# Window attention and row attention in one kernel: the value projection in two row tiles, and a new order of moves and exponentials on ScalarE

## The diff under test

The tiles of the values get the batch as their outer axis. Each 128-partition product of the value projection becomes two products of 64 partitions, one for each batch, with the 64 x 64 block of the weights, and each batch writes its own PSUM bank: those of the transposed scores for chunk 0, those of the scores for all others. TensorE computes the values of chunk i + 2 after the first half of the weighted values instead of before it. ScalarE takes the first exponentials between the queries and the first key move, and the second key move stands behind the output move. VectorE adds the residual of chunk i - 1 ahead of the first normalization of chunk i. The banks in which the input is transposed at the start change too.

```diff
--- before.py
+++ after.py
@@ -140,7 +140,7 @@
 
         q_t = [sb(f"q_t{u}", [P, 2, WP, Q]) for u in range(2)]
         k_bd = [sb(f"k_bd{u}", [P, 2, WP, HEADS, Q]) for u in range(2)]
-        v_bd = [sb(f"v_bd{u}", [P, WP, 2, HEADS, 2, DS]) for u in range(V_BUFS)]
+        v_bd = [sb(f"v_bd{u}", [P, 2, WP, HEADS, 2, DS]) for u in range(V_BUFS)]
         scores_s = [sb(f"scores_s{u}", [P, 2, NW, Q]) for u in range(2)]
         row_max = [sb(f"row_max{u}", [P, 2, NW]) for u in range(2)]
         probs_t = [sb(f"probs_t{u}", [P, 2, WP, P]) for u in range(2)]
@@ -162,7 +162,7 @@
         s_bank = ps("s_bank", [P, 2, 512])
         pt_bank = ps("pt_bank", [P, 2, 512])
         o0_bank = ps("o0_bank", [P, 512])[:, :]
-        v_bank, ot_bank, proj_bank = s_bank[:, 0], o1_bank, pt_bank
+        ot_bank, proj_bank = o1_bank, pt_bank
         o_bank = (o0_bank, o1_bank)
         xt_bank = (pt_bank[:, 0], pt_bank[:, 1], o0_bank, o1_bank)
 
@@ -171,10 +171,11 @@
 
         def x_bank(i):
 
-            return xt_bank[i % 4] if i < ROWS else xt_bank[i % 2] if i < CHUNKS - LOADS else o0_bank
-
-        def values_bank(i):
-            return (o0_bank, o1_bank)[i] if i < 2 else v_bank
+            return xt_bank[i % 4] if i < CHUNKS - LOADS else o0_bank
+
+        def values_banks(i):
+
+            return pt_bank[:, :, 0:HT] if i == 0 else s_bank[:, :, 0:HT]
 
         zeroed = sem("zeroed")
         table_in = sem("table_in")
@@ -412,14 +413,16 @@
                 last.then_inc(s_done, 1)
 
             def values(i):
+
                 if i == 0:
-                    pe.wait_ge(xt_moved, ROWS - 1)
-                elif i == 1:
-                    pe.wait_ge(xt_moved, ROWS)
+                    pe.wait_ge(xt_moved, ROWS + 2)
                 else:
-                    pe.wait_ge(s_moved, 2 * (i - 1) + 1)
+                    pe.wait_ge(s_moved, 2 * i)
                 for t in range(WP):
-                    last = pe.matmul(values_bank(i)[:, t * P:(t + 1) * P], xn[i % 2][:, t * P:(t + 1) * P], w_v, start=True, stop=True)
+                    for b in range(2):
+                        rows = slice(b * C, (b + 1) * C)
+                        last = pe.matmul(values_banks(i)[:, b, t * C:(t + 1) * C], xn[i % 2][rows, t * P:(t + 1) * P],
+                                         w_v[rows, rows], start=True, stop=True)
                 last.then_inc(v_done, 1)
 
             def transpose_scores(i, half):
@@ -427,7 +430,7 @@
                 if i >= 2:
                     pe.wait_ge(x1_done, X1_PARTS * (i - 1))
                 else:
-                    pe.wait_ge(xt_moved, CHUNKS - LOADS)
+                    pe.wait_ge(v_moved, 2)
                 for n in range(2 * HEADS):
                     last = pe.transpose(pt_bank[:, half, n * P:(n + 1) * P],
                                         scores_s[i % 2][:, half, 2 * n:2 * n + 2].rearrange("p w2 k -> p (w2 k)"), ident[:, :])
@@ -444,7 +447,7 @@
                         for t2 in range(2):
                             last = pe.matmul(by_window[t2 * Q:(t2 + 1) * Q, :, b, h],
                                              probs_t[i % 2][:, half, t2 * HEADS + h, b * Q:(b + 1) * Q],
-                                             v_bd[i % V_BUFS][:, 2 * half + t2, b, h], start=True, stop=True)
+                                             v_bd[i % V_BUFS][:, b, 2 * half + t2, h], start=True, stop=True)
                 last.then_inc(pv_done, 1)
 
             def transpose_o(i):
@@ -476,7 +479,6 @@
             values(0)
             values(1)
             for i in (ROWS + 2, ROWS + 3):
-                pe.wait_ge(xt_moved, i - 1)
                 transpose_x(i)
             pe.wait_ge(params_out, PARAMS_OUT)
             for i in range(CHUNKS - 2):
@@ -485,7 +487,7 @@
                     if i:
                         pe.wait_ge(o_ready, 2 * i - 1)
                     else:
-                        pe.wait_ge(v_moved, 2)
+                        pe.wait_ge(xt_moved, ROWS + 3)
                     transpose_x(CHUNKS - LOADS + i)
                 transpose_scores(i, 0)
                 scores(i + 1)
@@ -495,12 +497,12 @@
                 transpose_scores(i, 1)
                 if i:
                     transpose_o(i - 1)
-                values(i + 2)
                 if i < LOADS:
                     pe.wait_ge(xt_moved, CHUNKS - LOADS + i + 1)
                 if i in (GN_X, GN_X1):
                     pe.wait_ge(gn_step, GN_STEPS * (1 if i == GN_X else 2) + 4)
                 weigh_values(i, 0)
+                values(i + 2)
                 if i:
                     pe.wait_ge(exp_done, 2 * i + 2)
                     project(i - 1)
@@ -625,20 +627,21 @@
             act.wait_ge(heads_set, HEADS * P // D)
             act.wait_ge(scaled, 2)
 
-            def move_qk(i):
+            def move_q(i):
                 act.wait_ge(qk_done, i + 1)
                 act.activation(q_t[i % 2][:].rearrange("p b w q -> p b (w q)"), qk_bank[:, :, 0:HT], ACT.Identity,
                                bias=bias_qs[:, :], scale=SCALE).then_inc(q_moved, 1)
-                for h in range(HEADS):
-                    act.activation(k_bd[i % 2][:, :, :, h], qk_bank[:, :, HT:T].rearrange("p b (w k) -> p b w k", k=Q), ACT.Identity,
-                                   bias=bias_k_bd[:, h:h + 1], scale=head_mask[:, h:h + 1]).then_inc(k_moved, 1)
+
+            def move_k(i, h):
+                act.activation(k_bd[i % 2][:, :, :, h], qk_bank[:, :, HT:T].rearrange("p b (w k) -> p b w k", k=Q), ACT.Identity,
+                               bias=bias_k_bd[:, h:h + 1], scale=head_mask[:, h:h + 1]).then_inc(k_moved, 1)
 
             def move_values(i):
                 act.wait_ge(v_done, i + 1)
                 for w2 in range(2):
                     half = slice(w2 * HALF, (w2 + 1) * HALF)
-                    act.activation(v_bd[i % V_BUFS][half].rearrange("p t b h w d -> p (t b h) w d")[:, :, w2, 0:D],
-                                   values_bank(i)[half, :].rearrange("p (n d) -> p n d", d=D),
+                    act.activation(v_bd[i % V_BUFS][half].rearrange("p b t h w d -> p b (t h) w d")[:, :, :, w2, 0:D],
+                                   values_banks(i)[half].rearrange("p b (n d) -> p b n d", d=D),
                                    ACT.Identity).then_inc(v_moved, 1)
 
             def exponentials(i, half):
@@ -653,21 +656,27 @@
                                bias=bias_v).then_inc(ot_moved, 1)
 
             move_x(ROWS)
-            move_qk(0)
+            move_q(0)
+            for h in range(HEADS):
+                move_k(0, h)
             move_x(ROWS + 1)
-            move_qk(1)
+            move_q(1)
+            for h in range(HEADS):
+                move_k(1, h)
             move_values(0)
             move_values(1)
             move_x(ROWS + 2)
             move_x(ROWS + 3)
             for i in range(CHUNKS - 2):
-                move_qk(i + 2)
+                move_q(i + 2)
+                exponentials(i, 0)
                 if i < LOADS:
                     move_x(CHUNKS - LOADS + i)
-                exponentials(i, 0)
+                move_k(i + 2, 0)
                 exponentials(i, 1)
                 if i:
                     move_o(i - 1)
+                move_k(i + 2, 1)
                 if i in (GN_X, GN_X1):
                     act.preload_act_table(ACT.Sqrt)
                     group_root(*((0, 1) if i == GN_X else (1, 0)))
@@ -765,7 +774,7 @@
             dve.wait_ge(v_cleared, V_BUFS)
             for u in range(V_BUFS):
                 for w2 in range(2):
-                    part = v_bd[u][w2 * HALF:(w2 + 1) * HALF].rearrange("p t b h w d -> p (t b h) w d")
+                    part = v_bd[u][w2 * HALF:(w2 + 1) * HALF].rearrange("p b t h w d -> p (b t h) w d")
                     dve.memset(part[:, :, w2, D:DS], 1.0).then_inc(ones_set, 1)
             x_statistics(ROWS - 1)
 
@@ -907,9 +916,9 @@
                 find_max(i + 1, 1)
                 if i < LOADS:
                     x_statistics(CHUNKS - LOADS + i)
+                if i:
+                    add_residual(i - 1)
                 normalize_o(i, 0)
-                if i:
-                    add_residual(i - 1)
                 if i == GN_X1 - 1:
                     dve.wait_ge(batch_set, 1)
                     dve.tensor_reduce(batch_mask[:, :], batch_sel[:], AX_X, ALU.add).then_inc(f_bias_made, 1)
```

More of the change, by code:

```diff
@@ L909, in _ @@
                     x_statistics(CHUNKS - LOADS + i)
-                normalize_o(i, 0)
                 if i:
                     add_residual(i - 1)
+                normalize_o(i, 0)
                 if i == GN_X1 - 1:
```

## The computation

```python
x = x + shifted_window_attention(_gn(x), W_qkv, b_qkv, rel_pos, W_out, b_out)
x = x + row_attention(_gn(x), Wf, bf, Wg, bg, Wh, bh)

# _gn: group normalization, 32 groups over (H, W, C/32)
# shifted_window_attention: windows of 8x8 tokens, shift 4, 2 heads of 32
qkv = xw @ W_qkv + b_qkv
sim = einsum('bwphc,bwqhc->hbwpq', q, k) * scale + rel_pos[:, ri, rj]
sim = where(mask, -inf, sim)
out = einsum('bwpq,bwqc->bwpc', softmax(sim), v) @ W_out + b_out
# row_attention: every image row of 64 tokens for itself
out = einsum('bhij,bhjo->bhio', sigmoid(f @ g^T), x @ Wh + bh)
```

## Where the time went without the edit

| What | Value |
|---|---|
| time, median of 3 runs | 209.55 us (208.84 to 209.56) |
| profiled execution, its own time | 209.74 us |
| its span in the trace | 208.0 us |
| TensorE matmul busy | 183.3 us (88%) |
| TensorE weight load busy | 145.9 us (70%) |
| VectorE busy | 151.7 us (73%) |
| ScalarE busy | 147.6 us (71%) |
| GpSimd busy | 74.9 us (36%) |
| share of the chain that ended last | TensorE 64%, VectorE 15%, ScalarE 11% |
| L633, ScalarE, one move of keys (x32) | mean 775 ns |
| L640, ScalarE, one move of values (x28) | mean 602 ns |
| L647, ScalarE, one exponential (x32) | mean 609 ns |
| L846, VectorE, one part of the residual (x48) | mean 389 ns |
| TensorE clock granted, 36 to 140 us of the span | 1.00 of full |

### Profiler output for the unedited kernel

One profiled execution on the slowest core, in us unless ns is written; L12 is line 12 of the kernel. 1 busy time (PEld: TensorE's weight loads), 2 busy tenths in 40 slices (PEclk: granted clock), 3 DMA queues, 4 the chain that ended last, 5 costly groups with the idle time before them and its releaser, 6 DMA issues.

```text
span 208.0 us, 6245 instructions
## 1 busy us (share of the span) xinstructions
PE 183.3 (88%) x2584; PEld 145.9 (70%) x2584; DVE 151.7 (73%) x359; ACT 147.6 (71%) x253; POOL 74.9 (36%) x126
## 2 busy tenths in 40 slices
PE   1655967999999899999999988879899999999991
PEld 1444655788777677877778757657788888888870
DVE  0599864767899679777797989857975775766641
ACT  2430469796669966876668796685978878878780
POOL 8999509344653465445664333300000000000000
PEclk9965599999999999999999999999999999999999
DMA  6787910000000000000000000000132323323224
GB/s 136 142 173 177 204 41 2 3 2 3 3 3 0 3 3 0 5 3 0 3 3 0 3 3 0 3 0 3 32 73 64 92 50 78 78 52 90 64 51 105
DMA packets 35453, 9.12 MB, mean 44 GB/s; under 512 B 35345, under 2 KB 35409, under 8 KB 35425
## 3 DMA queue, kind: packets, MB, share of 16 engines
q1 hardware_dynamic: 34624, 8.61, 18.4%
q0 software_dynamic: 800, 0.11, 0.6%
HBM read 4.52 MB, written 4.19 MB: 42 GB/s over the span
## 4 chain that ended last, share of the span: by engine, by line
PE 64%; DVE 15%; ACT 11%; SPq 3%; issue 2%; DMA 1%; POOL 1%; POOLq 0%; DVEq 0%
PE s_bank L410 7%; PE o_bank L555 7%; PE pt_bank L432 7%; PE qk_bank L522 6%; PE s_bank L531 6%; PE o_bank L445 6%; PE qk_bank L392 6%; PE s_bank L422 5%; PE o_bank L541 3%; DVE score_bias L758 3%; PE pt_bank L466 3%; PE o_bank L456 2%; ACT v_bd L640 2%; DVE image L846 2%; SPq L262 2%
## 5 line engine op out<-in xcount | busy, mean ns | idle before, releaser
L337 POOL TENSOR_TENSOR scores_s<-scores_s,row_max 128x512 f32<-128x512 f32 x32 | 32.7, 1042 | 49.4 <-DVE row_max L827 49.4
L924 DVE TENSOR_TENSOR h_bd<-qk_bank,bias_h 64x512 f32<-64x512 f32 x32 | 22.0, 689 | 16.4 <-PE qk_bank L522 15.9
L822 DVE TENSOR_TENSOR scores_s<-s_bank,score_bias 128x512 f32<-128x512 f32 x32 | 20.6, 685 | 16.5 <-PE s_bank L410 16.4
L630 ACT ACTIVATE q_t<-qk_bank,bias_qs 128x512 f32<-128x512 f32 x16 | 11.0, 688 | 20.6 <-PE qk_bank L392 20.6
L331 POOL TENSOR_SCALAR xn<-image,rstd,shift 128x32 f32<-128x32 f32 (+1 forms) x42 | 19.7, 481 | 9.4 <-PE o_bank L422 7.8
L633 ACT ACTIVATE k_bd<-qk_bank,bias_k_bd,head_mask 128x512 f32<-128x512 f32 x32 | 23.0, 775 | 0.0
L432 PE MATMUL pt_bank<-ident,scores_s 128*128 128x128 f32 x128 | 20.6, 284 | 2.7 <-ACT image L614 1.2
L445 PEld LDWEIGHTS o_bank<-v_bd,probs_t 128*64 128x64 f32 x512 | 17.7, 137 | 7.4 <-issue 5.0
L445 PE MATMUL o_bank<-v_bd,probs_t 128*64 128x66 f32 x512 | 21.6, 227 | 0.0
L647 ACT ACTIVATE probs_t<-pt_bank 128x512 f32<-128x512 f32 x32 | 17.9, 609 | 4.9 <-PE pt_bank L432 4.8
L410 PE MATMUL s_bank<-k_bd,q_t 64*64 64x128 f32 x512 | 17.7, 275 | 3.1 <-ACT k_bd L633 1.6
(11 more groups left out here) (110 smaller groups left out, 347.4 us busy)
## 6 DMA issues: line engine op xcount, KB each, us to landing
x_in<-in_x_dram SPq DMA_DIRECT2D x28, 128.0 KB, 3.0
out_dram<-y_out SPq DMA_DIRECT2D x28, 128.0 KB, 2.2
x_in<-in_x_dram SPq DMA_DIRECT2D x8, 64.0 KB, 2.3
out_dram<-y_out SPq DMA_DIRECT2D x8, 64.0 KB, 1.9
rel_run<-in_L_conv_rel_pos_dram SPq DMA_DIRECT2D x4, 28.2 KB
bias_qkv<-in_L_conv_b_qkv_dram POOLq DMA_DIRECT2D x6, 0.2 KB, 2.4
w_qkv_bd<-in_L_conv_W_qkv_dram SPq DMA_DIRECT2D x2, 48.0 KB, 2.1
bias_fg<-in_L_conv_bf_dram POOLq DMA_DIRECT2D x4, 0.0 KB, 2.7
```

The source lines that it names most:

```text
L337: pool.tensor_tensor(p, p, row_max[i % 2][:, half].unsqueeze(2).to_broadcast([P, NW, Q]), ALU.subtract).then_inc(s_shifted, 1)
L822: dve.tensor_tensor(scores_s[i % 2][:, half].rearrange("p w k -> p (w k)"), s_bank[:, half], bias, ALU.add).then_inc(s_moved, 1)
L924: dve.tensor_tensor(h_bd[i % 2][half].rearrange("j s p b q c -> j (s p b) q c")[:, :, q], h_bank[half, :].rearrange("p (n c) -> p n c", c= ...
```

## On the chip

New time over old: 1.0137, so slower.

| What | Before | After |
|---|---|---|
| time, median of 4 runs | 209.24 us (208.84 to 209.56) | 212.38 us (212.26 to 212.51) |
| profiled execution, its own time | 209.74 us | 212.51 us |
| its span in the trace | 208.0 us | 210.7 us |
| TensorE matmul busy | 183.3 us | 184.0 us |
| TensorE weight load busy | 145.9 us | 145.3 us |

The ratio of the times is 1.0137, with a 95% interval of 1.0107 to 1.0168: slower by 1.4%, or 3.1 us. The busy times hardly moved; the loss is in the order of the work and shows only along the chain.

What follows compares the result with a forecast made beforehand. TensorE was taken to bound the repeating part, end to end in each 6.44 us chunk, with ScalarE carrying the chain at the two statistics chunks. 1.1 + 1.4 + 0.6 − 0.5 = +2.6 us gave 212.1 us, range 206.4 to 213.3.

Steps and rivals of the forecast that it cites:

- its two largest terms: Second key move ahead of the table loads at two statistics chunks, +1.4 us; longer value projection over 14 chunks, +1.1 us.
- The row tiles do not make the value projection faster: Value projection on TensorE: 8 pairs of 128-column loads at 0.11 us, plus a start, about 1.03 us instead of 0.95.
- the start of a separately tiled group: Value projection on TensorE: 0.18 us on top of 0.88 us of loads, taken from the weighting of the values.
- 0.08 us more in each of 14 chunks: Value projection on TensorE: about 1.03 us instead of 0.95 in every chunk, +1.1 us in all.
- The early exponentials end no wait in the repeating part: ScalarE in the repeating chunks: taking the first exponentials earlier removes no wait; no time was entered in the sum.
- The key move at the two statistics steps: ScalarE at two chunks with group statistics: second key move delays table loads by about 0.7 us each, +1.4 us.
- The residual ahead of the first normalization: VectorE, chunk before the second statistics: the residual waits for the projection where normalization had filled that wait, +0.6 us.
- What a start without bank waits saves: Start of the kernel: no waits for banks there, estimated to take 0.5 us off the time.

## Review

### Why the prediction was right in size, and where its steps missed

The prediction was 212.1 us with a range of 206.4 to 213.3, and slower at 0.61; 212.38 us was measured. The mechanisms of its two largest terms held; several terms were mis-sized and partly offset each other, so that the sum came out this close is in part luck. Measured from the first scores to the last result on VectorE, where both traces can be compared, the kernel lost 2.85 us.

**The row tiles do not make the value projection faster: right.** The prediction said that halved streaming would not help because each of twice as many loads still has 128 columns, and put the group at 1.03 us. It takes 1.04 us instead of 0.95. With 64-column loads the values and the projection behind them fell from 1.63 to 1.05 us; with half the streamed columns the group stayed at 1.01. Two loads of 128 columns for two row tiles run side by side, and eight such pairs, 0.11 us apart, make 0.88 us of the group. The Trainium skill, page "TensorE: Matmul & The Clock Gate", section "LDWEIGHTS (loading the stationary operand)", has the time of a load go by its columns and not by its rows; an estimate by that page's formula is 107 ns for 128 columns. The traces agree, with 0.97 us for eight pairs, of which the last record is 0.19.

**Why the group is longer than before: size right, cause half right.** The prediction charged 0.18 us for the start of a separately tiled group, and laid it to the row tiles. With full-width products in the new place the same group took 1.09 us. So the cost comes from the place: behind the first weighting of the values, between a 128*64 and a 64*64 group, both kinds of value projection pay a start, whereas before it followed transposes that used the whole array in the same way. The row tiles are 0.05 us faster than full-width products there, which leaves 0.09 us net. The Trainium skill, page "TensorEngine Tiling (Array Packing)", section "Key Properties", says that a change of tiling mode drains TensorE; the new place has one such change more in each chunk, and the 0.14 us between 0.95 and 1.09 for unchanged products agrees with that.

**"0.08 us more in each of 14 chunks": the count missed.** Two of the 14 groups, at 66.34 and 120.89 us, run beside ScalarE's chain over the table loads and cost nothing, and the first one took 1.11 us where it had taken 1.16. The other eleven lost 0.04 to 0.10 us each, about 0.9 us together and not 1.1. The new place may be hard to undo: with a bank for each batch the projection must wait until both halves of the scores' banks have been read, which in the kernel before ended at 105.22 us while the projection started at 104.88. In the old place the row tiles would thus wait an estimated 0.3 us in each chunk; no run tried it.

**"The early exponentials end no wait in the repeating part": this step missed.** It read the waits of the kernel before, where that is so. But TensorE's new place for the values brings the weighting forward, and with ScalarE's old order it waits for the exponentials: with ScalarE's and VectorE's old orders put back and the row tiles kept, the chunk grew from 6.53 to 6.64 us and the kernel took 212.65 us, no less than with the new orders. With the key move or the residual put back alone the chunk stayed at 6.53, so the 0.11 us belongs to the exponentials. They are needed to pay for the new place. The sum did not suffer, because the changed kernel has them early.

**The key move at the two statistics steps, +1.4 us: right.** The prediction saw that the second key move now stands ahead of the two table loads that the chain waits for. The chain from the statistics to the next scores grew by 0.67 us twice, and with that one key move put back it was 6.38 us both times, 1.3 us less in all. The time of that kernel, 211.09 us, agrees but mixes two groups of executions.

**The residual ahead of the first normalization, +0.6 us in the chunk before the second statistics: near there, but incomplete.** It costs 0.45 us there. The prediction overlooked that in the first chunks the transpose of the input writes the bank that this normalization reads. There it cost another 0.54 us up to the first statistics. Less 0.30 us that it saves behind the second table loads this makes about 0.7 us, by the trace of the kernel with the residual alone put back.

**What a start without bank waits saves, 0.5 us: mis-sized.** From the first scores to the second scores, the stretch that the new banks of the start can shorten, it is 36.11 - 27.94 = 8.17 us instead of 36.52 - 28.24 = 8.28, so 0.11 us. The saving was not tried by itself. Another 0.3 us ahead of the first scores belongs to one execution and not to the change.

**The main cause**, then: the change bought nothing on the engine that bounds the repeating part, since the loads of the stationary operand fill the time that halved streaming freed, and its reorderings each put work in front of something that the chain waits for: 1.34 us for a key move ahead of two table loads, about 0.9 us for a value projection in a place where it needs its own start, and about 0.7 us for a residual ahead of a normalization. Less the 0.1 us of the start this is 2.8 us, against the 2.85 us between the traces. The key move and the residual were each shown by putting them back alone; that TensorE's order makes the 0.9 us rests on full-width products in the new place, which took 1.09 us and not 0.95.

### What to carry to other kernels

Before a product is split into row tiles, compare the loads and not only the streaming: here the stationary operand had 128 columns and the moving one 64, the loads set the pace, and splitting doubled their number. Count also how often neighbouring groups differ in their tiles: here the new place cost a group 0.14 us and the row tiles gave 0.05 back. Count only the groups that lie on the chain. A reordering that looks idle in the repeating part must be read at the irregular steps (statistics, table loads, extra transposes), where another engine carries the chain; and orders of several engines are one change together, so that undoing one half may gain nothing.

### What the runs showed of the hardware

A short spell of low clock near the start moves the whole kernel by about 1.5 us. In the profiled execution with the second key move put back, the granted clock was 0.50, the lower of the two levels (1.2 of 2.4 GHz), from 26 to 30 us and 0.66 on average up to 32; in the one with the residual put back it was 1.00. The windows of these two kernels, in this order (stretch, its length, busy time and count of each engine, granted clock, DMA share, GB/s):

```profile
28.00:30.00 2.00, 1.75 (x33) 1.78 (x37) 0.02 (x1) 0.64 (x2) 0.00 (x0) 0.50 0.04 8
```

```profile
28.00:30.00 2.00, 1.75 (x48) 1.47 (x48) 0.53 (x2) 0.64 (x2) 0.00 (x0) 1.00 0.04 8
```

The chain of the first shows the price: the same 32 records took 1.10 us in the other, and the queries and keys behind them 1.53 instead of 0.90, together 1.52 us.

```profile
28.25 1.99 PE s_bank L411 x32
30.24 1.53 PE qk_bank L393 x16
```

TensorE had sat idle for 1.15 us before these scores, waiting for a key move; but in the other traces it sat idle there for 1.15 to 1.61 us and the scores took 1.10 us. Executions of the kernel before, too, came out in two groups, 208.8 to 209.8 us and 210.9 to 211.7 us; that the same spell separates them is likely by the distance, but only one execution with it was profiled. What decides whether the clock drops is open; no run tried it.

The granted clock must be read beside the durations: with the residual put back the profile gives 1.00 from 24 to 26 us, yet the 16 records of queries and keys that start at 24.08 took 2.03 us, as in the kernel before at 0.50, and 1.02 us in later chunks.

The other surprise is that a group of unchanged full-width products takes 0.95 or 1.09 us depending on its place between other groups, and that the output projection took about 0.49 us instead of 0.59 behind values with the same 64*64 tiles, by records of two groups that interleave.
